# One wait of TensorE moved from the head of each expert into each of its tiles, in a graph and mixture-of-experts kernel

## The chip, the cores and the metric

The kernel runs on one core of a Trainium2 chip. The metric is device time in microseconds (us) of one execution; timed runs are given as a median. A core has TensorE (PE, matmuls; its weight loads are listed as PEld), VectorE (DVE), ScalarE (ACT), GpSimd (POOL) and SyncE (SP, which here only issues DMAs). The engines run their own instruction lists in order and wait for each other by semaphores. The trace gives the granted clock of TensorE as a share of 2.4 GHz: 1.00 or 0.50, the two levels of 2.4 and 1.2 GHz.

## What is computed

Four layers over 1250 nodes of 768 values follow one another, each added to its input: a relational graph network of three layers, a mixture of experts with one expert per token (called m0 here), a graph convolution, and a transformer block whose feed-forward part is a mixture with two experts per token (m1). The two mixtures are what the change touches:

```python
# m0: one of 8 experts per token, relu
h = jax.nn.relu(x @ Wi_e) @ Wo_e          # 768 -> 384 -> 768
acc = acc + w_e[:, None] * h

# m1: two of 8 experts per token, gelu
h = jax.nn.gelu(xn2 @ w1 + bb1, approximate=False)
acc = acc + g[:, None] * (h @ w2 + bb2)   # 768 -> 384 -> 768
```

The reference runs every token through every expert and weighs most of it with zero. The kernel sorts the tokens by expert and computes only the chosen ones.

## The kernel before

Numbers in f32 are split into a high and a low f16 half, so that each f32 product becomes three f16 matmuls: high by high, low by high and high by low (the helper `three`, L1662 to L1667).

In an expert stage the tokens are sorted into tiles of 128 slots; each tile belongs to one expert, and each expert has at least one tile. With the data used here m0 has 15 tiles (3, 1, 3, 4, 1, 1, 1, 1 for the eight experts) and m1 has 26 (1, 9, 1, 1, 3, 3, 3, 5). These counts are known only on the chip, so each engine loops over `Fori(lo, hi)` with bounds that it reads from `expert_start_i`.

For each expert the first weight (w1, 768 x 384) and the second (w2, 384 x 768) come as f32 from HBM, 1152 KB each, into one buffer each (`wraw`; `w2_raw_first` in m0, `w2_raw` in m1), and are split into two alternating f16 buffers: `whi`/`wlo` and `w2_hi`/`w2_lo` (the profile drops digits: `w_raw_first`, `w_raw`, `w_hi`, `w_lo`). ACT copies the high halves (L729), DVE subtracts to get the low halves (L1337), each in three parts. A part done on DVE adds one to the semaphore `w1_split` or `w2_split`; three make a whole weight.

The split for expert x+1 is woven into the first tile of expert x, on ACT and DVE alike: parts 0 and 1 of w1 after the first two blocks of hidden values, part 2 after the tokens of the next tile, and the three parts of w2 at the very end of the tile. SP asks for the next first weight once `w1_split` says that the buffer has been read (L445, L448), and for the next second weight once `w2_split` says so (L458, L459). SP takes these in turn, in one list.

A tile on PE (function `experts`, L1918 to L1943) is:

1. wait for the tile's transposed tokens, `gt_hi` from ACT and `gt_lo` from DVE;
2. three blocks of 18 products 128x128 of the first weight (L1927 to L1929), each block into one of two PSUM banks, so the third block waits until DVE has taken the first `ht_lo` (L1924);
3. twelve products that transpose the next tile's tokens (L1906);
4. wait for all three `ht_lo` of the tile (L1932) and for the output halves of the previous tile (L1933, L1934);
5. the second products, 128x384: 18 in m0, 20 in m1, where two carry the bias (L1937).

Per block ACT makes `ht_hi` (L747; in m1 L750 and L751) and DVE `ht_lo` (L1358; in m1 L1361). At the end ACT and DVE scale one half of the output each (L758, L1369), and POOL scatters the tile by an indirect DMA and gathers the tokens of a later one.

Ahead of the loop over an expert's tiles PE waits for `w1_split` (L1916) and `w2_split` (L1917) of that expert.

Of the kernel before, what the change touches and what calls it, by code (L numbers as in the profile page):

```python
# [54 lines left out]
def build(nc, a, out):  # L55
# [7 lines left out]
    with ctx:  # L63
        sems = {}

        def sem(name):
            if name not in sems:
                sems[name] = ctx.enter_context(nc.semaphore(name))
            return sems[name]
# [334 lines left out]
        def nth(tag):  # L404

            return {"m0": 1, "m1": 2}[tag]

        def block_of(tag):

            return EXPERTS * (nth(tag) - 1)  # L410
# [1217 lines left out]
        def _(pe):  # L1628
# [33 lines left out]
            def three(p, xs, ws, first=True, last=True):  # L1662

                (xh, xl), (wh, wl) = xs, ws
                pe.matmul(p, xh, wh, start=first, stop=False)  # L1665
                pe.matmul(p, xh, wl, start=False, stop=False)  # L1666
                return pe.matmul(p, xl, wh, start=False, stop=last)  # L1667
# [232 lines left out]
            def turn_tokens(tag, t):  # L1900

                pe.wait_ge(sem(f"{tag}_gathered"), 16 * (t + 1))
                for k in range(2 * KD):
                    lhs = row(rows_ring, t % 3, 128 * k, 128 * (k + 1), 128)
                    q = k % KD
                    ins = pe.matmul(ps[:, 2 * (k // KD) + q // 4, (q % 4) * 128:(q % 4 + 1) * 128], lhs, ident16[:, :], start=True, stop=True)  # L1906
                ins.then_inc(sem(f"{tag}_turned"), 1)

            def experts(tag):
                turn_tokens(tag, 0)  # L1910
                for x in range(EXPERTS):
                    w1h, w1l = (w[:, x % 2, 0:KD * HID].rearrange("p (k n) -> p k n", k=KD) for w in (whi, wlo))
                    w2h, w2l = (w[:, x % 2, :].rearrange("p (k n) -> p k n", k=KH) for w in (w2_hi, w2_lo))
                    lo = pe.value_load(expert_start_i[0:1, x:x + 1], min_val=0, max_val=SLOT_TILES[tag])
                    hi = pe.value_load(expert_start_i[0:1, x + 1:x + 2], min_val=1, max_val=SLOT_TILES[tag])
                    pe.wait_ge(sem("w1_split"), 3 * (block_of(tag) + x + 1))  # L1916
                    pe.wait_ge(sem("w2_split"), 3 * (block_of(tag) + x + 1))  # L1917
                    with pe.Fori(lo, hi) as t:  # L1918
                        pe.wait_ge(sem(f"{tag}_tokens_high"), t + 1)
                        pe.wait_ge(sem(f"{tag}_tokens_low"), t + 1)  # L1920
                        for hc in range(KH):
                            f = slice(128 * hc, 128 * hc + 128)
                            if hc == 2:
                                pe.wait_ge(sem(f"{tag}_h_low"), KH * t + 1)  # L1924
                            for k in range(KD):
                                p = ps[:, 6 + hc % 2, 0:128]
                                pe.matmul(p, w1h[:, k, f], gt_hi[:, k, :], start=(k == 0), stop=False)  # L1927
                                pe.matmul(p, w1h[:, k, f], gt_lo[:, k, :], start=False, stop=False)
                                ins = pe.matmul(p, w1l[:, k, f], gt_hi[:, k, :], start=False, stop=(k == KD - 1))  # L1929
                            ins.then_inc(sem(f"{tag}_h_full"), 1)  # L1930
                        turn_tokens(tag, t + 1)
                        pe.wait_ge(sem(f"{tag}_h_low"), KH * (t + 1))  # L1932
                        pe.wait_ge(sem(f"{tag}_o_left"), t + 1)  # L1933
                        pe.wait_ge(sem(f"{tag}_o_right"), t + 1)  # L1934
                        for c in range(2):
                            if tag == "m1":
                                pe.matmul(ps[:, 4 + c, 0:384], b2_pick[:, x, :], b2_parts[:, 384 * c:384 * (c + 1)],  # L1937
                                          start=True, stop=False)
                            for k in range(KH):
                                ins = three(ps[:, 4 + c, 0:384], (ht_hi[:, k, :], ht_lo[:, k, :]),  # L1940
                                            (w2h[:, k, 384 * c:384 * (c + 1)], w2l[:, k, 384 * c:384 * (c + 1)]),
                                            tag == "m0" and k == 0, k == KH - 1)
                            ins.then_inc(sem(f"{tag}_o_full"), 1)  # L1943
                pe.wait_ge(sem(f"{tag}_tokens_high"), hi + 1)
                pe.wait_ge(sem(f"{tag}_tokens_low"), hi + 1)
                pe.nop().then_inc(sem(f"{tag}_turned"), TABLE_COLS[tag])
# [20 lines left out]
            for s in range(1, NT):  # L1967
                if s == 5:
                    table("m0")
                edge_sums(s)  # L1970
            pe.wait_ge(sem("adj_sum"), NT)
            experts("m0")

            def source_sums(k, s):
# [178 lines left out]
            table("m1")  # L2153
            pe.wait_ge(sem("b2_split"), 1)
            experts("m1")


# [37 lines left out]
```

## Time and profile before

| what | value |
| --- | --- |
| timed runs, median of 3 | 3514.16 us (3512.17 to 3520.86) |
| profiled execution | 3507.2 us |
| its span, first to last instruction | 3505.4 us |
| PE busy | 3040.8 us, 87% of the span |
| DVE busy | 1817.3 us, 52% |
| ACT busy | 823.8 us, 24% |
| POOL busy | 350.4 us, 10% |
| mean granted clock of TensorE | 0.923 |

The span is the profiled execution's; 1.8 us of its time lie around the span. A busy share is an average over stages that are bound by different things. The expert stage m0 lies from about 2020 to 2180 us, m1 from about 3230 to 3490 us of the span. A row of the timeline gives the start, the duration, the engine, the line and the operation, and in brackets how long the engine stood idle before it and what ended that.

### The profile page before, as it was taken

To read this page: it belongs to the slowest core of one execution; us is meant where nothing else is said; L and a number is where in the kernel's file an instruction comes from. 1 tells how busy PE (TensorE), PEld (TensorE's weight loads), DVE (VectorE), ACT (ScalarE), POOL (GpSimd) and SP (SyncE) were. 2 spreads that over 40 slices of the span, in tenths; PEclk is the share of its full clock that TensorE was granted. 3 is DMA by queue.
4 is the path that set the end of the run, shared out by engine and by line. 5 is a ranking of instruction groups with operands and counts; after the bars stand their busy time and mean duration, and the time that the engine had idled before them with its cause. 6 is when DMAs were issued, how large, how long until landed. Compare 5 with 4: busy or idle time off the path is not lost. (4 is left out here: it accounts for less than half of the span.)

```text
span 3505.4 us, 64104 instructions
## 1 busy us (share of the span) xinstructions
PE 3040.8 (87%) x22186; PEld 2251.3 (64%) x22187; DVE 1817.3 (52%) x4329; ACT 823.8 (24%) x1585; POOL 350.4 (10%) x201
## 2 busy tenths in 40 slices
PE   6999997889999999999998785798887888865886
PEld 4655553457778888888887564376655765564654
DVE  7777767751131111221313453665887778777352
ACT  1011101110010000010001243112543654352452
POOL 0000000000001101010100021221000000002222
PEclk8999999999999999999999797899888988885998
DMA  4111212012200000000100165210000000005575
GB/s 94 48 42 43 82 58 68 1 26 51 56 1 32 16 32 27 18 28 14 54 14 22 56 208 178 70 58 19 5 14 14 10 5 14 14 10 136 141 188 118
DMA packets 79872, 182.65 MB, mean 52 GB/s; under 512 B 10636, under 2 KB 52935, under 8 KB 76648
## 3 DMA queue, kind: packets, MB, share of 16 engines
q1 hardware_dynamic: 52338, 93.01, 8.5%
q0 software_dynamic: 13088, 39.26, 4.9%
q10 hardware_dynamic: 14286, 48.28, 4.9%
q8 instruction: 97, 1.59, 0.2%
q14 instruction: 63, 0.52, 0.1%
HBM read 134.40 MB, written 49.94 MB: 53 GB/s over the span
## 5 line engine op out<-in xcount | busy, mean ns | idle before, releaser
L1665 PE MATMUL ps<-whi,hT_hi 128*125 128x384 f16 (+1 forms) x1700 | 570.8, 336 | 14.6 <-DVE hT_lo L1010 6.3
L1666 PE MATMUL ps<-wlo,hT_hi 128*125 128x384 f16 (+1 forms) x1700 | 570.0, 335 | 0.0
L1667 PE MATMUL ps<-whi,hT_lo 128*125 128x384 f16 (+1 forms) x1700 | 569.8, 335 | 0.0
L1815 PE MATMUL ps<-y_hi,adj 125*125 125x384 f16 (+1 forms) x1400 | 463.3, 332 | 0.0
L1816 PE MATMUL ps<-y_lo,adj 125*125 125x384 f16 (+1 forms) x1400 | 463.2, 332 | 0.0
L1189 DVE SCALAR_TENSOR_TENSOR acc<-ps,inv_cnt,acc 125x384 f32 (+1 forms) x170 | 109.0, 641 | 471.9 <-PE ps L1816 471.9
L1665 PEld LDWEIGHTS ps<-whi,hT_hi 128*125 (+1 forms) x1700 | 233.3, 137 | 76.9 <-issue 8.8
L1666 PEld LDWEIGHTS ps<-wlo,hT_hi 128*125 (+1 forms) x1700 | 233.7, 137 | 58.4
L1667 PEld LDWEIGHTS ps<-whi,hT_lo 128*125 (+1 forms) x1700 | 233.3, 137 | 58.7
L497 POOL CAST whi<-wraw 128x2304 f16<-128x2304 f32 (+3 forms) x31 | 56.2, 1814 | 2023.1 <-PE ps L1667 1471.5
L1175 DVE TENSOR_TENSOR y_lo<-ps,y_hi 125x384 f32 x120 | 66.9, 558 | 317.3 <-ACT y_hi L659 317.3
L659 ACT ACTIVATE y_hi<-ps 125x384 f32 x120 | 58.9, 491 | 722.3 <-PE ps L1667 722.3
L1816 PEld LDWEIGHTS ps<-y_lo,adj 125*125 x1400 | 191.1, 136 | 44.4
L1815 PEld LDWEIGHTS ps<-y_hi,adj 125*125 x1400 | 191.1, 136 | 44.5
L1569 DVE TENSOR_TENSOR p_lo<-p,p_hi 125x500 f16<-125x500 f32 x300 | 190.2, 676 | 46.8 <-ACT p L867 41.9
L1927 PE MATMUL ps<-gt_hi,whi 128*128 128x128 f16 x738 | 146.8, 236 | 50.5 <-DVE w_lo L1337 29.0
L867 ACT ACTIVATE p<-ps 125x500 f32<-125x500 f32 x300 | 178.8, 634 | 0.0
L1532 DVE TENSOR_REDUCE row_max<-ps 125x1 f16<-125x1250 f32 x120 | 169.4, 1455 | 17.9 <-PE ps L2063 15.1
L2063 PE MATMUL ps<-k_a,q_a 128*125 128x512 f16 x360 | 123.0, 473 | 59.5 <-DVE row_max L1532 54.2
L1847 PE MATMUL ps<-oh_dst,oh_src 128*125 128x512 f16 x720 | 159.7, 325 | 11.8 <-DVE oh_dst L1208 10.7
L596 ACT ACTIVATE hT_hi<-ps 128x500 f16<-128x500 f32 x120 | 52.3, 491 | 464.6 <-PE ps L1686 464.6
L2106 PE MATMUL ps<-q_a,k_a 128*125 (+1 forms) x600 | 149.8, 291 | 10.7 <-ACT q_b L853 10.7
(341 smaller groups left out, 6405.1 us busy)
## 6 DMA issues: line engine op xcount, KB each, us to landing
wraw<-in_rel SPq DMA_DIRECT2D x12, 1344.0 KB, 6.2
wraw<-in_wi SPq DMA_DIRECT2D x8, 1152.0 KB, 5.8
w_raw_first<-in_wo SPq DMA_DIRECT2D x8, 1152.0 KB, 8.7
wraw<-in_w SPq DMA_DIRECT2D x8, 1152.0 KB, 6.0
w_raw<-in_w SPq DMA_DIRECT2D x8, 1152.0 KB, 8.1
wraw<-in_rel SPq DMA_DIRECT2D x6, 1152.0 KB, 5.5
early_products<-early_hi ACTq DMA_DIRECT2D x6, 980.0 KB
early_products<-early_lo ACTq DMA_DIRECT2D x6, 980.0 KB
```

The costliest lines, as they stand in the source:

```text
L867: act.activation(p32[:TP, (5 * h2 + kp) % 4, :], p, ACT.Exp, scale=HD ** -0.5).then_inc(sem("exp_done"), 1)
L1532: dve.reduce_max(row_max[:TP, h2, t:t + 1], ps[:TP, b:b + 3, :].rearrange("p a b -> p (a b)")[:, :N], AX_X).then_inc(sem("max_free"), 1)
L1569: dve.tensor_tensor(p_lo[:TP, h2, 2 * kp:2 * kp + 2, 0:QC], p32[:TP, (5 * h2 + kp) % 4, :].rearrange("p (a b) -> p a b", b=QC), p_hi[:TP, ...
L1665: pe.matmul(p, xh, wh, start=first, stop=False)
L1666: pe.matmul(p, xh, wl, start=False, stop=False)
L1667: return pe.matmul(p, xl, wh, start=False, stop=last)
L1815: pe.matmul(ps[:TP, 2 + u, 0:Oc], x, ys_hi[:TP, s, 0:Oc], start=(s == 0), stop=False)
L1816: ins = pe.matmul(ps[:TP, 2 + u, 0:Oc], x, ys_lo[:TP, s, 0:Oc], start=False, stop=(s == NT - 1))
L1847: ins = pe.matmul(ps[:TP, 2 * q + c, :w], oh_src[:, v, 0:TP], oh_dst[:, v, c0:c0 + w], start=False, stop=False, skip_group_check=True)
L1927: pe.matmul(p, w1h[:, k, f], gt_hi[:, k, :], start=(k == 0), stop=False)
L2063: ins = pe.matmul(ps[:TP, max_bank(i) + c, :w], q_a[:, h2, t * TP:(t + 1) * TP], k_a[:, h2, c0:c0 + w], start=True, stop=True)
L2106: pe.matmul(p, k_a[:, h2, kt * TP:(kt + 1) * TP], q_a[:, h2, bass.ds(qc * QC, QC)], start=True, stop=False)
```

## The change

One line moves on PE. The wait for the second weight's split no longer stands ahead of an expert's tiles; it stands in each tile, ahead of the second products, among the waits that are there already. The counts that are waited for are the same, so every tile of an expert waits for the same value. Nothing changes in what ACT, DVE, POOL and SP issue.

```diff
                     pe.wait_ge(sem("w1_split"), 3 * (block_of(tag) + x + 1))
-                    pe.wait_ge(sem("w2_split"), 3 * (block_of(tag) + x + 1))
                     with pe.Fori(lo, hi) as t:
                         pe.wait_ge(sem(f"{tag}_tokens_high"), t + 1)
...
                         turn_tokens(tag, t + 1)
                         pe.wait_ge(sem(f"{tag}_h_low"), KH * (t + 1))
+                        pe.wait_ge(sem("w2_split"), 3 * (block_of(tag) + x + 1))
                         pe.wait_ge(sem(f"{tag}_o_left"), t + 1)
                         pe.wait_ge(sem(f"{tag}_o_right"), t + 1)
```

The lists below are the instructions of PE at the head of the first expert of m0, from reading the expert's bounds to its first products; what an instruction waits for stands in brackets. Before:

```order
L1914 TENSOR_LOAD expert_start_i
L1914 ISA x2
L1915 TENSOR_LOAD expert_start_i
L1915 ISA x2
L1918 UNCONDITIONAL_BRANCH [waits w2_split,w1_split]
L1918 ISA
L1927 MATMUL ps<-gt_hi,whi 128x128 [waits m0_tokens_low,m0_tokens_high]
```

With the change, where each line after the removed one has a number lower by one:

```order
L1914 TENSOR_LOAD expert_start_i
L1914 ISA x2
L1915 TENSOR_LOAD expert_start_i
L1915 ISA x2
L1917 UNCONDITIONAL_BRANCH [waits w1_split]
L1917 ISA
L1926 MATMUL ps<-gt_hi,whi 128x128 [waits m0_tokens_low,m0_tokens_high]
```

The head of the expert no longer waits for the second weight. Further on in the same tile PE goes from the transposing products (L1906) to the second products. Before:

```order
L1906 MATMUL ps<-ident,rows_ring 128x128
L1932 REGISTER_ALU
L1665 MATMUL ps<-w_hi,ht_hi 128x384 [waits m0_o_right,m0_o_left,m0_h_low]
L1666 MATMUL ps<-w_lo,ht_hi 128x384
L1667 MATMUL ps<-w_hi,ht_lo 128x384
```

With the change:

```order
L1906 MATMUL ps<-ident,rows_ring 128x128
L1931 REGISTER_ALU
L1665 MATMUL ps<-w_hi,ht_hi 128x384 [waits m0_o_left,m0_o_right,w2_split,m0_h_low]
L1666 MATMUL ps<-w_lo,ht_hi 128x384
L1667 MATMUL ps<-w_hi,ht_lo 128x384
```

The first of the second products now waits for the split as well. DVE, which both waits are for, has the same list in both kernels; this is its end of an expert's first tile and the beginning of the tile after it:

```order
L1369 TENSOR_SCALAR out_ring<-ps,slot_gate 128x384
L1337 TENSOR_TENSOR w_lo<-w_raw_first,w_hi 128x768 [waits w2_high] x3
L1376 ISA
L1376 COMPARE_AND_BRANCH
L1381 REGISTER_ALU
L1381 COMPARE_AND_BRANCH
L1382 UNCONDITIONAL_BRANCH
L1382 ISA
L1358 SCALAR_TENSOR_TENSOR ht_lo<-ps,ht_hi 128x128 [waits m0_h_high]
```

The three parts of the next expert's second weight stand ahead of the next tile's `ht_lo` on DVE, and nothing moves there.

## Rows read from the trace of the kernel before

**Rows 1.** Waits in m0: engine, line, releaser: us in total, times, longest.
```profile
PE ps L1927 <- DVE w_lo L1337: 16.6, 4, 4.2
```

**Rows 2.** Waits in m1, the same columns.
```profile
PE ps L1927 <- DVE w_lo L1337: 12.4, 3, 4.2
```

**Rows 3.** L1917 on PE's sequencer: count, ns, first and last start.
```profile
L1917 PEldq EVENT_SEMAPHORE  x16: 51/51/51, 2024.0 to 3435.5; - x16
```

**Rows 4.** Timeline of PE in m0: start, us, engine, line, operation, idle before.
```profile
2034.18 0.22 PE L1927 MATMUL ps<-gt_hi,whi 128*128 128x128 f16 x1
...
2038.31 0.23 PE L1927 MATMUL ps<-gt_hi,whi 128*128 128x128 f16 x1 [1.95 <-DVE ht_lo L1358]
...
2040.26 0.32 PE L1665 MATMUL ps<-w_hi,ht_hi 128*128 128x384 f16 x1
...
2061.96 0.27 PE L1927 MATMUL ps<-gt_hi,whi 128*128 128x128 f16 x1 [4.18 <-DVE w_lo L1337]
...
2068.42 0.34 PE L1665 MATMUL ps<-w_hi,ht_hi 128*128 128x384 f16 x1
...
2071.36 0.22 PE L1927 MATMUL ps<-gt_hi,whi 128*128 128x128 f16 x1
...
2075.46 0.23 PE L1927 MATMUL ps<-gt_hi,whi 128*128 128x128 f16 x1 [1.93 <-DVE ht_lo L1358]
...
2129.81 0.27 PE L1927 MATMUL ps<-gt_hi,whi 128*128 128x128 f16 x1 [4.12 <-DVE w_lo L1337]
...
2157.53 0.26 PE L1927 MATMUL ps<-gt_hi,whi 128*128 128x128 f16 x1 [4.21 <-DVE w_lo L1337]
...
2163.99 0.34 PE L1665 MATMUL ps<-w_hi,ht_hi 128*128 128x384 f16 x1
```

**Rows 5.** Timeline of DVE in m0.
```profile
2058.73 2.73 DVE L1337 TENSOR_TENSOR w_lo<-w_raw_first,w_hi 128x768 f16<-128x768 f32 x3
...
2068.07 0.29 DVE L1358 SCALAR_TENSOR_TENSOR ht_lo<-ps,ht_hi 128x128 f16<-128x128 f32 x1
```

**Rows 6.** Timeline of SP's queue in m0: the loads' issues.
```profile
2057.12 0.37 SPq L448 DMA_DIRECT2D wraw<-in_wi  x1
2061.49 0.37 SPq L459 DMA_DIRECT2D w_raw_first<-in_wo  x1
```

**Rows 7.** DMA landings, last number us: m0's w1, w2; m1's w2, w1, w1.
```profile
wraw<-in_wi SPq DMA_DIRECT2D x8, 1152.0 KB, 5.8
...
DMA to landing us min/median/max: 5.5/8.7/9.4
...
DMA to landing us min/median/max: 7.5/8.1/10.5
...
wraw<-in_w SPq DMA_DIRECT2D x8, 1152.0 KB, 6.0
...
wraw<-in_w SPq DMA_DIRECT2D x1, 1152.0 KB, 8.4
```

**Rows 8.** Timeline of PE in m1.
```profile
3252.13 0.27 PE L1927 MATMUL ps<-gt_hi,whi 128*128 128x128 f16 x1 [4.15 <-DVE w_lo L1337]
...
3258.43 0.33 PE L1937 MATMUL ps<-b_parts,b_pick 40*128 40x384 f16 x1 [0.77 <-DVE ht_lo L1361]
...
3355.09 0.27 PE L1927 MATMUL ps<-gt_hi,whi 128*128 128x128 f16 x1 [4.14 <-DVE w_lo L1337]
...
3369.71 0.23 PE L1927 MATMUL ps<-gt_hi,whi 128*128 128x128 f16 x1 [1.92 <-DVE ht_lo L1361]
```

**Rows 9.** Timeline of ACT in m0.
```profile
2057.08 2.30 ACT L729 ACTIVATE w_hi<-w_raw_first 128x768 f16<-128x768 f32 x3
```

**Rows 10.** Stretches: us, busy and (count) by engine, PEclk, DMA share, GB/s.
```profile
2062.00:2067.00 5.00, 5.00 (x48) 5.00 (x49) 1.54 (x3) 2.01 (x4) 0.30 (x1) 0.50 0.82 252
2423.10:2425.80 2.70, 2.70 (x9) 1.12 (x10) 2.70 (x5) 0.00 (x0) 0.00 (x0) 0.50 0.62 169
```

**Rows 11.** Timeline of PE far from the experts: a longer pause.
```profile
2423.04 0.53 PE L2051 MATMUL ps<-hT_hi,whi 128*128 128x418 f16 x1 [3.15 <-DVE v_parts L1494]
```

## The prediction, made before the changed kernel was run

> **What bounds the kernel now.** TensorE (PE) is the busiest engine, so the question is where it stands still in the two expert stages, which the change alone touches: 15 tiles in m0 and 26 in m1. I read the waits of these two stretches first. PE waited 4 times for w_lo (the low half of the second weight's split on DVE) in m0, 16.6 us in all, and 3 times in m1, 12.4 us [rows 1, 2]: 29.0 us, 0.8% of the span. The wait stands ahead of 16 experts, but only 7 pay. The split for the next expert is made during the first tile of an expert; where the expert has a second tile it is over long before the next expert, and where it has only one, PE runs into it. In m0 these are one start at 2061.96 and a run of three from 2129.81 to 2157.53, in m1 one at 3252.13 and a pair, the second of it at 3355.09 [rows 4, 8]. Each costs more than its 4.2 us: PE begins again at a granted clock of 0.50, the 1.2 GHz level [rows 10].
>
> Then I looked for a place where the program already does what the change asks for: a tile that follows a split without that wait. This is the second tile of an expert. At 2034.18 PE goes straight on into the new tile, runs two blocks of 18 products of the first weight, and pauses 1.95 us for ht_lo before the third, at full clock; its second products start at 2040.26 [rows 4]. So a wait is left behind: the third block needs the first ht_lo, and DVE works in order, so ht_lo stands behind the same split.
>
> **The change, part by part.** *The wait at its new place.* DVE issues the three parts of w_lo ahead of every ht_lo of the next tile, and PE waits for all three ht_lo of the tile just before. So w2_split has always been reached there: the new wait is never the one that ends last, and nothing queued behind it on PE (the 18 or 20 second products) is held by it. What remains is its issue. It moves from the heads of 16 experts [rows 3] into 15 + 26 = 41 tiles; 25 more of 0.051 us are 1.3 us if none is hidden, 0 if they lie in the time in which PE's sequencer waits for ht_lo anyway. I take 0.8, nearer to the exposed end, since a tile has such a wait in any case but often a short one.
>
> *The seven starts.* Call T0 the end of the split on DVE, 0.5 us before PE's start of now. At the first, DVE takes 2.73 from 2058.73 [rows 5], so T0 is 2061.46 and PE starts at 2061.96. With the change PE does two blocks in the wait, at full clock, about 1.05 us each (36 products from 2034.18 to the pause at 2036.36 [rows 4]). The third block then starts T0 + 0.35, as at 2038.31, and ends 1 us later. But the tile is a split tile itself, and ScalarE (ACT) must copy the next first weight between its ht_hi of the first and second block. That weight was asked for at 2057.12 and lands 5.8 later, at 2062.9 [rows 6, 7]. ACT, free of the second weight's copies at 2057.08 + 2.30 = 2059.4 [rows 9], now waits there 3 us, which it did not do before: ht_hi of the second block stands behind that load. From there: first copy 0.8 and its low part 0.9 (thirds of 2.30 and 2.73 [rows 5, 9]), ht_lo 0.2, second copy and low part to about 2065.8, third ht_lo, and 0.35 later, as from 2068.07 to 2068.42 [rows 4, 5], the second products at 2066.1 instead of 2068.42. The gain at this point is 2.3 us, not 4.2 plus the low clock.
>
> *What is late next.* The second weight's next load is asked for at T0 (2061.49 [rows 6]), as before, and lands 8.7 later in the median, 5.5 to 9.4 [rows 7]. ACT's first part (0.8, and 0.1 to hand it over) and DVE's 2.73 follow, so the next T0 can't come before T0 + 12.3 in m0 and T0 + 11.7 in m1, where the median is 8.1 [rows 7]. Before, the three starts of the run were (2157.53 - 2129.81) / 2 = 13.9 us apart [rows 4]. From this the four terms:
> A, the start at 2061.96, followed by a second tile: that tile's third block can start at 2061.46 + 12.3 + 0.35 = 2074.1 instead of 2075.46: 1.4 us are kept of the 2.3 (0.7 if the load takes 9.4).
> B, the run of three in m0: two steps of 12.3 instead of 27.7 in all bring the last T0, 2157.0 (half a us before 2157.53), forward by 3.1 (1.7 at 9.4). In the last tile, which splits nothing, the third block starts T0 + 0.35, takes 1.9 at the low clock (48 products in 5.00 us [rows 10]), the 12 transposing products 1.3: second products at T0 + 3.7 instead of T0 + 7.0 (2163.99): 3.3 more. They begin at the low clock, which lasted at least 5.0 us after such a start (2061.96 to 2067 [rows 4, 10]); some 2 us of it there cost 1.0. B is 5.4, or 4.0 with slow loads; I take 4.6.
> C, the start at 3252.13, by A's steps with m1's loads: first weight 6.0, second 8.1 [rows 7]. The second products come about 2.0 before 3258.43 [rows 8], and there the second load is early enough, so 2.0 stays.
> D, the pair in m1: T0 of 3355.09 is 3354.6, and the first of the pair brings it forward by 0.4 to 2.0: the second weight leaves 2.0 as at C, but the first weight's load varies (one took 8.4 [rows 7]), and then ACT waits up to the time at which it starts now. The third block of the following tile can start at T0 + 11.7 + 0.35, which is 3366.65 less that gain, instead of 3369.71 [rows 8]: 3.1 and 0.4 to 2.0, less 0.5 where the load takes 8.6. I take 4.0, from 3.0 to 5.0.
> Sum: 1.4 + 4.6 + 2.0 + 4.0 = 12.0 us.
>
> *The clock.* After A and D the pause before that third block grows from 1.9 to about 3.1 us, since PE arrives earlier by more than the split does. The 1.95 us pause left PE at full clock; 3.15 us at 2423.04 left it at 0.50 [rows 10, 11]. So I expect the low level in these two tiles: a block and the 12 transposing products at 0.104 instead of 0.058 us each are 1.4 us, and a few second products 0.7 more: 2.1 each, 4.2 in all. If the clock holds this is 0; if also the 2.2 to 2.5 us pauses ahead of the second products lower it, it is far more (third rival).
>
> 12.0 - 4.2 - 0.8 = **7.0 us gained**. The profiled execution took 3507.2 us, the span 3505.4, with 1.8 around it, and is 7 us below the median of the three timed runs; from its own time the change gives 3500.2, from the median 3514.16 - 7.0 = 3507.2. I forecast 3507.
>
> *A rule of the Trainium skill against the load as the bound.* The trace lands 1152 KB in 5.5 to 9.4 us. "DMA: Bandwidth & Descriptors" (Anatomy of one DMA) fits 2.0 us and the bytes at 436 GB/s, which is an estimate of 4.7 us; by it no load would bind. That is the first rival; the trace disagrees with it, by a factor near two for the second weight.
>
> **The rivals.** *All of the wait is gained (0.06).* If no load binds, the start goes like a second tile. There the end of the previous products to the own second products took 2040.26 - 2034.18 = 6.1; at the first start it was 2068.42 - 2057.78 = 10.6 (the wait of 4.18 included). 4.5 us for each of 7 is 31 us: 3483. For it: the copies for that pattern take ACT and DVE less than the wait. Against it: the landings above, and that the model tile carries no split of its own.
>
> *The next load takes it all back (0.22).* If the second weight lands in 9.4 rather than 8.7 and the first in 8.4, ACT and DVE reach each next split when they do now. A and C shrink to under 1, D to 2.5, B to 3, and the clock takes 4.2 and the new waits 1.3: 1 to 2 us, 3512. For it: one second load in m0 did take 9.4, and the first load follows from the same engines' copies. Against it: the median.
>
> *The clock falls in every new tile (0.07), and the kernel gets slower.* Place: the second products of each of the 7 tiles. PE now pauses there 2.2 to 2.5 us for the third ht_lo, 1.9 us of work after a first pause of 1.9. If the clock is lowered in that pause, the 18 second products, 2.94 us now (2068.42 to 2071.36 [rows 4]), take twice that, an estimate; 7 times 2.9 is 20 us, with the 4.2 from above, against 12.0 gained: 13 us slower, 3527. It decides from about four of the seven on. For it: a 3.15 us pause lowered the clock. Against it: 1.95 us did not [rows 4], and the loss is hidden where the next load binds.
>
> *The change doesn't do what it says* can be left aside: PE's order of instructions shows the wait in its new place.
>
> **How the numbers follow.** The forecast has 0.65, the load rival 0.22, the slower clock 0.07, the full gain 0.06. A measurement of this kernel can tell about 0.3%, 10.5 us, from no change. The forecast's ends: with the clock holding and the waits hidden it gains 12 to 13 (3501), with late loads and a little more low clock 2 (3512); some 0.18 of its 0.65 lie beyond 10.5. Faster is 0.18 + 0.06 = 0.24, slower 0.07, within 0.69. The three timed runs spread from 3512.17 to 3520.86, so I widen these ends by 2 us and the range is 3499 to 3514; it leaves out the full gain and the slower clock, 0.13, and some 0.06 of tails.
>
> **What would show it.** PE's 7 waits for w_lo (29.0 us) are gone. In their place: PE waits for ht_lo of L1358 and L1361, ahead of the third block and of the second products, more than now; ACT waits for DMA of wraw (and w_raw) at the seven starts, which is new; consecutive starts 12 to 12.5 us apart on the split's side. Both stages shorter, together by 5 to 9 us, and the granted clock at 0.50 in the tiles after A and D. If ACT shows no wait for wraw, the first rival is right; if the second products of the seven tiles run at 0.50, the third. The forecast is wrong if the stages are as long as before, or shorter by over 13 us, or if a stage outside them moves.

## Result

| | median, us | runs | lowest to highest |
| --- | --- | --- | --- |
| before | 3513.84 | 14 | 3503.64 to 3520.86 |
| changed | 3507.13 | 14 | 3501.96 to 3511.83 |

The ratio is 0.9984, with a 95% interval from 0.9977 to 0.9992: 5.6 us faster by the ratio (0.0016 of 3514), 2.8 to 8.1 by its ends. That is a real gain, and smaller than the 10.5 us named as what a measurement can tell.

The profiled execution of the changed kernel took 3511.83 us, its span 3510.0. It is the slowest of its 14, while the profiled one of before (3507.2) took less than 13 of the 14 timed runs of that kernel. So the two spans are not compared; the two expert stages are, from a stage's first product with the first weight to its last second product. The first two rows are the stretches m0 and m1 of the kernel before:

```profile
2024.95:2166.76 141.81, 117.33 (x1259) 95.38 (x1260) 72.84 (x116) 63.74 (x117) 30.79 (x28) 0.89 0.59 198
3237.25:3476.85 239.60, 209.32 (x2235) 155.05 (x2236) 97.76 (x171) 115.55 (x251) 67.07 (x51) 0.96 0.61 151
```

And of the changed kernel (stretch, us, then busy time of PE, PEld, DVE, ACT and POOL, granted clock, DMA share, GB/s):

```profile
2025.99:2163.30 137.31, 112.75 (x1259) 88.90 (x1260) 71.46 (x116) 62.99 (x117) 31.72 (x28) 0.93 0.61 204
3237.38:3480.82 243.44, 215.28 (x2236) 156.12 (x2236) 97.68 (x171) 115.70 (x251) 68.19 (x51) 0.93 0.60 148
```

m0 is 4.5 us shorter and its clock rises from 0.89 to 0.93. m1 is 3.8 us longer in this execution and its clock falls from 0.96 to 0.93. Between m0 and m1 lie 1074.1 us instead of 1070.5, in code that the change doesn't touch (1070.5 to 1079.1 over the twelve profiles of this document): such drift is why one profile can't carry the total.

The prediction said that the two stages would be shorter by 5 to 9 us together. In this pair of profiles they are 0.7 us shorter (380.75 against 381.41), which its own list counts against it. The same products kept PE busy 4.6 us less in m0 and 6.0 us more in m1, and that difference goes with the clock.

PE's waits for ht_lo in the kernel before, ahead of the third block in m0 (at L1665 there were another 0.3 us), then ahead of the third block and of the second products in m1 (engine, line, releaser: us, times, longest):

```profile
PE ps L1927 <- DVE ht_lo L1358: 7.2, 6, 2.0
...
PE ps L1927 <- DVE ht_lo L1361: 9.0, 8, 1.9
PE ps L1937 <- DVE ht_lo L1361: 8.2, 25, 0.9
```

The waits of the changed kernel in m0:

```profile
PE ps L1926 <- DVE ht_lo L1358: 18.8, 10, 3.6
ACT whi L729 <- DMA wraw<-in_wi: 9.8, 3, 4.5
PE ps L1665 <- DVE ht_lo L1358: 5.0, 6, 2.3
ACT w_hi L729 <- DMA w_raw_first<-in_wo: 4.8, 3, 3.0
```

And in m1:

```profile
PE ps L1926 <- DVE ht_lo L1361: 17.9, 11, 3.7
PE ps L1937 <- DVE ht_lo L1361: 8.6, 21, 2.7
ACT whi L729 <- DMA wraw<-in_w: 5.7, 2, 4.4
ACT w_hi L729 <- DMA w_raw<-in_w: 5.3, 2, 2.8
```

PE's waits for w_lo [rows 1, 2] are gone, all 29.0 us. But PE's waits for ht_lo grew from 24.7 to 50.3 us in the two stages, so 25.6 of the 29.0 came back there. ACT, upstream of that, now waits for both weights' loads: for the first weight at five of the seven starts.

The timeline of PE in the changed kernel, at the first of the seven starts (2061.96 in [rows 4]) and then at the run of three (from 2129.81 there):

```profile
2062.96 0.23 PE L1926 MATMUL ps<-gt_hi,whi 128*128 128x128 f16 x1 [1.93 <-DVE ht_lo L1358]
2067.07 0.34 PE L1665 MATMUL ps<-w_hi,ht_hi 128*128 128x384 f16 x1 [1.98 <-DVE ht_lo L1358]
...
2076.89 0.23 PE L1926 MATMUL ps<-gt_hi,whi 128*128 128x128 f16 x1 [3.03 <-DVE ht_lo L1358]
...
2132.79 0.23 PE L1926 MATMUL ps<-gt_hi,whi 128*128 128x128 f16 x1 [1.93 <-DVE ht_lo L1358]
...
2146.49 0.23 PE L1926 MATMUL ps<-gt_hi,whi 128*128 128x128 f16 x1 [3.07 <-DVE ht_lo L1358]
...
2158.46 0.23 PE L1926 MATMUL ps<-gt_hi,whi 128*128 128x128 f16 x1 [3.56 <-DVE ht_lo L1358]
...
2160.54 0.32 PE L1665 MATMUL ps<-w_hi,ht_hi 128*128 128x384 f16 x1
```

The single pause of 4.2 us ahead of the tile has become two of about 2 inside it, and the pause of the tile behind has grown from 1.93 to 3.03. ACT at the same place:

```profile
2063.91 0.84 ACT L729 ACTIVATE whi<-wraw 128x768 f16<-128x768 f32 x1 [3.12 <-DMA wraw<-in_wi]
...
2073.05 2.31 ACT L729 ACTIVATE w_hi<-w_raw_first 128x768 f16<-128x768 f32 x3 [3.01 <-DMA w_raw_first<-in_wo]
```

SP asks for that second weight when the split of the one before is done (2059.97 + 2.73 = 2062.70, by the timeline of DVE), and it is there 10.3 us later. The row of DVE:

```profile
2059.97 2.73 DVE L1337 TENSOR_TENSOR w_lo<-w_raw_first,w_hi 128x768 f16<-128x768 f32 x3
```

The row of SP's queue:

```profile
2062.73 0.37 SPq L459 DMA_DIRECT2D w_raw_first<-in_wo  x1
```

And the landings of the second weight in m0 (5.5/8.7/9.4 before, and up to 10.5 in m1 [rows 7]), this one the longest:

```profile
DMA to landing us min/median/max: 5.5/8.1/10.3
```

### The profile page after: what moved, and what is told of

Read it like the earlier page. It is cut to its first block and busy times, and to the rows that moved or that the text cites. A ratio compares the mean times of both kernels' runs of the same rounds, so it can differ in the third digit from the quotient of the medians.

```text
span 3510.0 us, 64129 instructions
## 1 busy us (share of the span) xinstructions
PE 3043.8 (87%) x22186; PEld 2247.5 (64%) x22187; DVE 1816.6 (52%) x4329; ACT 823.0 (23%) x1585; POOL 352.8 (10%) x201
## 5 line engine op out<-in xcount | busy, mean ns | idle before, releaser
L1665 PE MATMUL ps<-whi,hT_hi 128*125 128x384 f16 (+1 forms) x1700 | 571.0, 336 | 14.6 <-DVE hT_lo L1010 6.3
L1665 PEld LDWEIGHTS ps<-whi,hT_hi 128*125 (+1 forms) x1700 | 233.4, 137 | 76.9 <-issue 8.8
L1926 PE MATMUL ps<-gt_hi,whi 128*128 128x128 f16 x738 | 135.6, 226 | 42.0 <-DVE ht_lo L1358 18.8
```

## Experiments

Two theories were set against each other. By the first, the gain stays small because the weights' loads come too late for a shorter tile: what PE no longer waits for at the head, ACT waits for a little later. By the second, what is lost is TensorE's clock, at pauses that are new.

**One stage at a time.** The wait goes into the tile in m0 alone, and stays at the head in m1; then the other way round.

```diff
+                    if tag != "m0":
+                        pe.wait_ge(sem("w2_split"), 3 * (block_of(tag) + x + 1))
                     with pe.Fori(lo, hi) as t:
...
-                        pe.wait_ge(sem("w2_split"), 3 * (block_of(tag) + x + 1))
+                        if tag == "m0":
+                            pe.wait_ge(sem("w2_split"), 3 * (block_of(tag) + x + 1))
```

> The wait for the second weight's split is moved into the tiles in m0 alone; m1 keeps it at the head of the expert. The theory (the next loads and the clock take back most of the 4.2 us per start) gives 5 us less than the kernel before: A about 0, B 4 to 5, the new waits under 0.5. If the whole wait were gained it would be 4 x 4.5 = 18 us less. If the loads take all of it back: within 1 us. In the trace: no wait of PE for w_lo in m0, three of them in m1, 12.4 us; ACT waits for DMA of wraw and w_raw_first in m0 alone.

> The same in m1 alone. In the two profiles at hand m1 became 3.8 us longer with the change, with low clock after C and D. The theory as predicted gives 2 to 4 us less than the kernel before (C 2, D 4, less 2 for the clock and 0.5 for the waits); if the low clock after C and D is the rule and not that one execution, it gives 0 to 4 us more. If the whole wait were gained: 13 us less.

m0 alone: 3507.22 us, ratio 0.9986 [0.9977, 0.9995], 4.9 us faster. m1 alone: 3507.55, ratio 0.9990 [0.9982, 0.9999], 3.5 us faster, 0.4 to 6.3. Stretches m0 and m1 with m0 alone changed:

```profile
2025.45:2162.79 137.34, 111.70 (x1259) 88.81 (x1260) 71.31 (x116) 62.82 (x117) 30.36 (x28) 0.94 0.62 204
3235.55:3477.51 241.96, 210.28 (x2235) 155.28 (x2236) 97.91 (x171) 115.28 (x251) 67.05 (x51) 0.96 0.60 149
```

m1, with m1 alone changed:

```profile
3239.34:3478.06 238.72, 210.82 (x2235) 153.61 (x2236) 97.51 (x171) 115.04 (x251) 68.01 (x51) 0.96 0.61 151
```

The gain in m0 repeats: 137.3 again, against 141.8. In m1 the stage varies by as much as is looked for: unchanged it took 239.6 and 242.0 in two profiles, changed 243.4 and 238.7. The timed runs give m1 some 3.5 us, the profiles give it none; its share is not settled better than that.

**The loads in parts.** Each weight is loaded in three parts of 384 KB, each with its own semaphore and asked for as soon as that third of the buffer has been split; ACT's copy of a part waits for that part. The same for w1. Once on top of the change, once on the kernel before, with the wait at the head.

```diff
-                        sp.wait_ge(sem("w2_split"), 3 * (block_of(tag) + x))
-                    sp.dma_start(w2_raw_of(tag)[:, :].rearrange("p (k n) -> p k n", k=KH),
-                                 w2[x].rearrange("(k p) n -> p k n", p=128)).then_inc(sem("w2_in"), 16)
+                    for i in range(3):
+                        if x:
+                            sp.wait_ge(sem("w2_split"), 3 * (block_of(tag) + x - 1) + i + 1)
+                        sp.dma_start(w2_raw_of(tag)[:, D * i:D * (i + 1)],
+                                     w2[x][128 * i:128 * (i + 1), :]).then_inc(sem(f"w2_in{i}"), 16)
...
-                    if i % 3 == 0:
-                        act.wait_ge(sem(f"{name}_in"), 16 * (block_of(tag) + x + 1))
+                    act.wait_ge(sem(f"{name}_in{i % 3}"), 16 * (block_of(tag) + x + 1))
```

> The change, and each weight of an expert is loaded in three parts with a semaphore for each: a part of the buffer is loaded again as soon as DVE has split that part, not when all three are split. If the loads are what takes the gain back, ACT's waits for wraw (15.5 us) and w_raw (10.1 us) shrink by over half, the starts of the run in m0 come 10 to 11 us apart instead of 12 to 13, and the kernel is 7 to 15 us faster than with the change alone, 13 to 20 us faster than before. If the loads are not the cause (queues of DVE and ACT, or the clock), it is within 2 us of the change alone.

> The kernel before with the weights loaded in three parts as in e3, the wait still at the head of the expert. ACT waits for no load there (0.4 us in all), so earlier loads have nobody to release: within 2 us of the kernel before by the theory. If loads cost the kernel before something that the trace does not show (contention with gathers and scatters), it changes by more.

On the changed kernel: 3487.03 us, ratio 0.9935 [0.9923, 0.9947], 22.8 us faster than before, more than was expected. On the kernel before: 3510.27, ratio 1.0000 [0.9991, 1.0009]. Neither edit does much alone, 5.6 and 0 us; together they give 22.8. The loads held the change back, and the wait at the head hid them. (In parts a weight is asked for sooner, and ACT can also begin with the first third of it; no run separates the two.) The changed kernel with loads in parts, ACT's waits for loads in m0 and in m1:

```profile
ACT w_hi L733 <- DMA w_raw_first<-in_wo: 1.1, 2, 0.7
...
ACT w_hi L733 <- DMA w_raw<-in_w: 4.0, 4, 1.2
```

And its two stretches:

```profile
2021.49:2150.65 129.16, 110.74 (x1259) 87.86 (x1260) 71.32 (x116) 63.15 (x117) 30.79 (x28) 0.94 0.63 214
3223.98:3451.62 227.64, 202.71 (x2235) 148.69 (x2236) 97.23 (x171) 115.43 (x251) 67.83 (x51) 0.99 0.64 155
```

ACT's waits for wraw are gone, and m0 and m1 are 12.7 and 12.0 us shorter than before. PE is busy 6.6 us less in each of them, with the same products and a clock of 0.94 and 0.99 where it was 0.89 and 0.96, so by PE's busy time about half of the stages' gain is clock; the rest is shorter waiting. The three splits of the run in m0 end 9.2 and 13.1 us apart, where 10 to 11 were expected (by the timeline of DVE: 2122.07, 2131.24, 2144.29). In the tile between the last two the clock fell, behind a pause of 3.67 us (2133.23). This is the fastest version found, ahead of both kernels.

The Trainium skill, "Perfetto Trace Analysis" (DMA Optimizations), says that splitting DMAs may let some start sooner and that the whole may end sooner if the DMA engines are mostly idle. Here the split gave nothing while PE waited at the head, and 17 us once it did not, with a DMA share of about 0.6 in the stages in either case.

**Which of the two loads.** The same with one weight's load in parts and the other whole, on the changed kernel.

> The changed kernel with only the second weight loaded in three parts (each asked for as soon as that part of its buffer is split, each with a semaphore of its own); the first weight comes in one piece, as before. Theory L2 (the second weight's load alone sets the distance of the starts): all that the version with both weights in parts gained is here too, about 23 us faster than the kernel before (3487 to 3491), and ACT waits for neither weight's copies, but for 1 us. Theory L12 (both loads bind: the second sets the distance of the splits, the first holds the second block's hidden values in the same tile): ACT no longer waits for w_raw, but 3 to 4.5 us for wraw at each new start that had 4.2 before; 8 to 14 us faster than before (3497 to 3503). Theory L1 (the first weight's load alone binds): like the change, 3505 to 3508.

> The changed kernel with only the first weight loaded in three parts; the second weight comes in one piece. Theory L12 (both loads bind): ACT's waits for wraw go, those for w_raw_first and w_raw grow (3 us to 4 us at each, since ACT arrives earlier and the load is asked for at the same time), 7 to 12 us faster than the kernel before (3499 to 3504), so a few us better than the change. Theory L2 (the second load alone): like the change, 3505 to 3508, with the same us of waits moved from wraw to w_raw. Theory L1 (the first load alone): about 23 us faster than before, 3487 to 3491.

The second weight in parts: 3500.62 us, ratio 0.9970 [0.9961, 0.9980], 10.5 us faster than before. The first weight in parts: 3495.88, ratio 0.9956 [0.9942, 0.9969], 15.4 faster. Beyond the change that is 4.9 and 9.8, and 17.2 for both: both bind, and the first weight more. Theory L12 had 3497 to 3503 and 3499 to 3504: the first result lies in its range, the second 3 us below, and there the second weight's load got faster too (below). m0 and m1 with the second weight in parts:

```profile
2022.64:2158.48 135.84, 113.19 (x1260) 87.57 (x1260) 71.13 (x116) 62.94 (x117) 30.79 (x28) 0.93 0.59 203
3237.62:3473.27 235.65, 210.31 (x2235) 152.63 (x2236) 97.34 (x171) 115.51 (x251) 67.13 (x51) 0.95 0.63 153
```

With the first weight in parts:

```profile
2024.68:2154.44 129.76, 111.17 (x1260) 88.15 (x1260) 71.68 (x116) 63.15 (x117) 31.64 (x28) 0.94 0.64 216
3230.27:3465.80 235.53, 210.27 (x2236) 154.31 (x2236) 97.85 (x171) 115.35 (x251) 67.77 (x51) 0.95 0.61 152
```

In m0 the first weight's load alone makes nearly the whole difference (129.8 against 129.2 with both); in m1, where the changed kernel took 238.7 to 243.4, each gives 3 to 8 us and both together 11 to 16. The second weight, still whole, also lands sooner in m0 when the first comes in parts. Its splits there, in the timeline of DVE:

```profile
2058.69 2.73 DVE L1341 TENSOR_TENSOR w_lo<-w_raw_first,w_hi 128x768 f16<-128x768 f32 x3
2068.36 2.70 DVE L1341 TENSOR_TENSOR w_lo<-w_raw_first,w_hi 128x768 f16<-128x768 f32 x3 [0.36 <-ACT w_hi L733]
```

And its landings:

```profile
DMA to landing us min/median/max: 5.6/6.0/8.0
```

The median falls from 8.1 to 6.0 us, and two splits end 9.6 us apart (2071.06 less 2061.42) instead of the 13.9 of the change. That the two loads slow each other where they overlap is the reading that fits; no run loaded one with the other wholly absent, nor without the gathers and scatters of POOL.

**The new wait's own cost.** The wait for the split is left out of the tile; the wait for ht_lo, which DVE makes behind the split, stands for it.

```diff
                         pe.wait_ge(sem(f"{tag}_h_low"), KH * (t + 1))
-                        pe.wait_ge(sem("w2_split"), 3 * (block_of(tag) + x + 1))
```

> The changed kernel with PE's wait for the second weight's split left out of the tile too: the wait for the tile's third ht_lo stands for it, since DVE issues the split ahead of that. It measures the issue of the new wait in 41 tiles. Theory N (the issue lies in the time in which PE waits for ht_lo anyway): the same as the change within 0.5 us, 3506.5 to 3507.5. Theory I (exposed, 0.051 us in each of 41 tiles): 2.1 us faster than the change, 3505. A waiting time at that semaphore that the profile does not name (the rival that the wait itself sometimes ends last) would show as more than 2.1 us, 3504 or less.

3505.93 us, ratio 0.9983 [0.9974, 0.9992], against 0.9984 for the change. The cost of the issue lies under what these runs resolve, and no saving above 2.1 us shows.

**The first weight's split later.** With both loads in parts, the three parts of the first weight's split go behind the tokens of the next tile, on ACT and DVE, so that they no longer stand ahead of ht_lo.

```diff
-                        if hc < 2:
-                            nxt(hc)
                     tokens_high(tag, t + 1)
-                    nxt(2)
+                    nxt(0, 1, 2)
```

> The changed kernel with both weights in three parts, and in an expert's first tile the first weight's split moved on ACT and DVE from between the blocks of hidden values to behind the tokens of the next tile. Theory Q (what is left of the waits is ht_lo behind the first weight's parts on ACT and DVE, about 1.7 us of them in each of 14 split tiles): the second products of each split tile begin 1 to 1.7 us earlier, 6 to 20 us faster than the version with both weights in parts and the old place (3487), so 3467 to 3481. Theory S (the split is only moved to where it holds the next tile: w1_split is ready later, and the 2.7 us on DVE stand ahead of its half of the output and of the second weight's split): PE's wait turns from ht_lo to w_lo of the first weight at the next head and to the output's bank; 0 to 15 us slower than 3487.

3492.67 us, ratio 0.9946 [0.9932, 0.9960]: no better than the old place (0.9935). In m0 PE waits for the first weight at the next head:

```profile
PE ps L1926 <- DVE wlo L1339: 5.8, 4, 1.5
```

And the stretch m0:

```profile
2029.66:2162.02 132.36, 110.78 (x1260) 87.27 (x1260) 71.76 (x116) 62.63 (x117) 33.38 (x28) 0.96 0.62 209
```

m0 is 3.2 us longer than with the old place, m1 0.9 shorter (226.7). In m0 the wait has only moved, as the second theory of that run had it; the wait for the output's bank, which that theory named too, does not appear.

**Shorter pauses ahead of the third block.** Six of the twelve transposing products go ahead of the third block, into the pause, on the changed kernel and on the version with loads in parts.

```diff
                             if hc == 2:
+                                turn_tokens(tag, t + 1, range(KD))
                                 pe.wait_ge(sem(f"{tag}_h_low"), KH * t + 1)
...
-                        turn_tokens(tag, t + 1)
+                        turn_tokens(tag, t + 1, range(KD, 2 * KD))
```

> The changed kernel with six of the twelve products that transpose the next tile's tokens moved on PE from behind the third block of hidden values to ahead of it, where PE waits for ht_lo. They fill 0.5 us of each such pause. Theory C (a pause of 1.9 us ahead of the third block sometimes costs TensorE its clock, 1.1 us a time, which the trace of the change shows 5 times in 10): the pauses become 1.4 us, none of these costs the clock, and the stages' mean granted clock rises from 0.93 to 0.95 or more. In tiles without a split the pause of 0.33 us is filled, and 0.5 us comes back ahead of the second products, 0.2 us lost in each of 25 tiles. In sum 0 to 5 us faster than the change (3502 to 3507). Theory W (the clock's falls do not hang on the length of that pause): the clock stays as it is, and the 25 tiles make it 4 to 5 us slower than the change, 3511 to 3512. If gathered tokens come late, PE waits there for the gather of rows_ring, more than the 2 times of now in m1, and it is slower still.

> The version with both weights loaded in three parts (3487.0 us), with the same six transposing products ahead of the third block. It had one fall of the clock after 11 pauses of 1.9 us, so there is little to win from the clock. Theory C: 1 us from the clock against 4 us lost in the tiles without a split: 3487 to 3491. Theory W: 3490 to 3492. Below 3485 it would mean that the 0.5 us of work in the pause is won outright, because ht_lo of the third block does not stand on the path that ends last.

On the changed kernel 3510.23 us, ratio 0.9996 [0.9987, 1.0005]; with loads in parts 3489.77, ratio 0.9938 [0.9925, 0.9951]. The first is some 3 to 4 us slower than the change (by medians and by ratios, with intervals that overlap), outside theory C's 3502 to 3507 and a little under theory W's 3511; the second lies in theory C's range, 0.2 us under theory W's, and is no better than without the edit. The waits of the first in m1:

```profile
PE ps L1940 <- DVE ht_lo L1361: 24.1, 26, 4.1
PE ps L1929 <- DVE ht_lo L1361: 12.2, 7, 3.0
```

And the stretch m1:

```profile
3232.54:3475.78 243.24, 205.48 (x2236) 148.95 (x2236) 96.88 (x171) 112.77 (x251) 67.23 (x51) 0.96 0.61 149
```

The pauses ahead of the third block became 1.2 to 1.6 us, and the clock did not fall behind any of them ahead of the second products (0 of 21 in these two profiles). But in the changed kernel with this edit it fell in or just ahead of the second products of four tiles, three times behind pauses of 2.15 to 2.77 us and once behind 4.13 us (3342.31). PE is busy 9.8 us less in m1 than in the changed kernel (205.5 against 215.3). But it waits 15.5 us more ahead of the second products (24.1 against 8.6) and only 5.7 less ahead of the third block (12.2 against 17.9), and the stage stays at 243: the transposing products had covered the last ht_lo. So the clock theory holds for the clock at that pause (m0 0.94 and m1 0.96, where the change had 0.93), and not for the time. In tiles that wait for ACT and DVE, faster products only wait longer.

## Why the prediction came out as it did

The total was forecast as 7.0 us gained and 3507; the medians differ by 6.7, the ratio gives 5.6, and the changed median is 3507.13. The mechanism was right: the wait turns into one for ht_lo, with ACT behind the loads. The terms were not all met, and that the total came so near is in part luck: A kept 1.4 less than forecast and D 2.3 less, B gained 2.0 more, and the clock took its share in other places.

*The wait at its new place* was right: PE shows no wait for w_lo, and leaving the wait out changes nothing that can be told. The 0.8 us for its issue stays open between 0 and 2.1.

*The seven starts* were right at the one worked out. ACT waited 3.12 us for wraw (forecast 3). From the end of the split, the second products began 7.0 us later before (2068.42 less 2061.46) and 4.4 now (2067.07 less 2062.70): 2.6 gained, forecast 2.3. It was less alike elsewhere: ACT waited for the first weight at five of the seven starts, from 1.26 us (C) to 4.54 (the first of the run).

*A: the step that failed* is that the second weight's load sets the next split at T0 + 12.3. It landed in 10.3, not 8.7, and the split ended 13.9 us after the one before (2073.93 + 2.70 less 2062.70), where it had been 13.7: nothing of the 2.6 was kept there. The forecast kept 1.4, 0.7 with a load of 9.4; landings of up to 10.5 stood in [rows 7], from m1. And the landing time that it took as given was no property of that load: with the first weight in parts it fell to 6.0. The first load does not only hold ht_hi in its own tile, as the forecast had it; it is the larger part of what binds in m0. At A the next first weight was asked for at 2068.77, 4.3 us before the second had landed; in the run at 2140.01, 1.3 us before, and there the second took 8.7.

*B: the run of three* was undersized. The splits there ended 12.6 and 12.1 us apart, by the timeline of DVE in the changed kernel, beside a forecast of 12.3 each:

```profile
2129.80 2.73 DVE L1337 TENSOR_TENSOR w_lo<-w_raw_first,w_hi 128x768 f16<-128x768 f32 x3
2142.36 2.73 DVE L1337 TENSOR_TENSOR w_lo<-w_raw_first,w_hi 128x768 f16<-128x768 f32 x3
2154.53 2.69 DVE L1337 TENSOR_TENSOR w_lo<-w_raw_first,w_hi 128x768 f16<-128x768 f32 x3 [0.60 <-ACT w_hi L729]
```

The last one's second products followed 3.3 us after its end (2160.54 less 2157.22), forecast 3.7, and ran at full clock, where the forecast had counted 1.0 for the low level. From the first of the three splits to the last tile's second products it was 34.6 us before (2163.99 less 2129.4) and is 28.0 now (2160.54 less 2132.53): 6.6 gained, forecast 4.6. Of this m0 as a whole kept 4.5: 1.6 went between A and B, where the clock fell behind a pause of 1.93 us (2100.88) that had kept it before (from one split's end to the next 30.3 before, 31.9 now).

*C and D* show from split to split. The splits of the pair, by the timeline of DVE in the changed kernel:

```profile
3341.16 2.72 DVE L1337 TENSOR_TENSOR w_lo<-w_raw,w_hi 128x768 f16<-128x768 f32 x3
3356.81 2.72 DVE L1337 TENSOR_TENSOR w_lo<-w_raw,w_hi 128x768 f16<-128x768 f32 x3
3368.47 2.70 DVE L1337 TENSOR_TENSOR w_lo<-w_raw,w_hi 128x768 f16<-128x768 f32 x3 [1.69 <-ACT w_hi L729]
```

After C the next split ended 12.4 us later, where it had been 14.2: 1.8 kept, forecast 2.0, though not for the reason given, since the second load did bind there (ACT waited 2.47 us for it). The pair's steps took 15.7 and 11.6 us, where they had been 14.1 and 14.8: 1.7 gained, forecast 4.0. The first step lost 1.5: PE ran at the low level behind its pauses of 1.92 and 2.68 us (3344.14, 3349.74). So C and D together kept 3.5 of 6.0. That this m1 is 3.8 us longer all the same comes from other places: 2.8 in the first tile, where the clock fell behind a wait of 0.93 us for the gather (3243.80) that the profile of before does not show, 2.2 between C and D, and 1.1 twice after D. The whole of m1 was forecast 3.5 shorter (6.0, less 2.1 and half of the 0.8); timed runs of m1 alone give 3.5, with an interval from 0.4 to 6.3, and the profiles none.

*The clock* fell in other places than forecast, and what it cost in all is not settled. It was to fall at the third blocks after A and D. Stretches of the changed kernel: A's second products, the third block after A, the tile after C, the third block after D, and a third block in m1 far from any start that paid:

```profile
2067.00:2072.50 5.50, 5.43 (x33) 3.14 (x34) 1.98 (x4) 0.83 (x2) 0.00 (x0) 0.69 0.88 293
2077.00:2082.00 5.00, 4.90 (x50) 3.56 (x49) 1.27 (x3) 1.67 (x3) 0.00 (x0) 1.00 0.88 314
...
3267.40:3273.00 5.60, 5.60 (x38) 4.07 (x39) 1.30 (x3) 1.44 (x3) 0.00 (x0) 0.50 0.92 280
3371.50:3376.00 4.50, 4.50 (x37) 3.40 (x38) 1.32 (x3) 1.44 (x3) 0.00 (x0) 0.62 1.00 300
3399.20:3402.60 3.40, 3.40 (x31) 3.02 (x31) 0.54 (x3) 0.81 (x3) 0.72 (x1) 0.51 1.00 183
```

It fell after D as forecast (0.62) and not after A (1.00, behind a pause of 3.03 us). It fell in A's second products instead (0.69), which is the third rival's mechanism at one place, and after C (0.50). In the run it fell behind the third-block pauses of 1.93 and 3.07 us too (2132.79, 2146.49). What the clock gives back in m0, where four starts at 0.50 are gone, was in the sum only through the times of the second products; there PE was busy 4.6 us less.

*The rivals.* That the next load takes it back was right at A and wrong at B. The full gain needed loads that don't bind: with both in parts, 22.8 of the 31 us appeared. The slower kernel did not come: of the seven tiles only three got a pause of about 2 us or more ahead of the second products (1.98, 2.25 and 2.68 us), and the clock fell from full in one of them. At C and at the first of the pair the second products began at the low level as well, but there the clock had fallen behind the tile's first pause.

The rule of "DMA: Bandwidth & Descriptors" (Anatomy of one DMA), in the Trainium skill, gives 2.0 us and the bytes at 436 GB/s as its fit, for a DMA that GpSimd issues; the estimate of 4.7 us for a whole weight took it for loads that SP issues, so it does not decide between the rivals. The fastest landings of a whole weight in these profiles took 5.3 us, and the medians were 5.7 to 8.7.

## What to carry to other kernels

A wait that is moved later shows its worth only if what it covered can also come earlier: ask what every load is waiting for at its issue, and whether a part of its buffer is free sooner than the whole. A landing time read from a trace belongs to that trace's overlap of loads; where the change moves the loads against each other, give it a range. And a cover that fills one pause is taken from another, as with the transposing products.

## What was not expected of the hardware

A pause of the same length kept the clock in one place and lost it in another: the third block of the same tile of m1, before (full clock behind it, 1.00) and changed (0.51, the last row of the stretches above). The timeline of PE before:

```profile
3396.29 0.23 PE L1927 MATMUL ps<-gt_hi,whi 128*128 128x128 f16 x1 [1.92 <-DVE ht_lo L1361]
```

Its stretch:

```profile
3396.30:3400.00 3.70, 3.45 (x39) 2.63 (x40) 1.29 (x3) 1.44 (x3) 0.79 (x1) 1.00 1.05 200
```

And of the changed kernel:

```profile
3399.12 0.23 PE L1926 MATMUL ps<-gt_hi,whi 128*128 128x128 f16 x1 [1.92 <-DVE ht_lo L1361]
```

In the expert stages of the profiles of before, the change and the first eight experiments, 24 of 89 pauses of 1.8 to 2.05 us ahead of products with the first weight, begun at full clock, were followed by the low level, and some nine in ten of those above 3 us. (Counted from the timelines: products behind such a pause stand 0.107 us apart and not 0.056. In 16 of the 89 the level fell within the block itself, in the others in the transposing products or just behind them, so the count depends a little, from 22 to 26, on where one stops looking.) The forecast took one pause of 1.95 us at full clock [rows 4] as a rule; over these profiles it is a chance of about one in four. Such a fall makes a three-tile expert of m1 1.1 us longer: from this third block to the one after the next split it is 27.7 us in the changed kernel (3399.12 to 3426.80), where it had been 26.5 (3396.29 to 3422.83).
